# A forward scan on VectorE in place of carried products for the message sums of a graph network's first phase

### Which function is being tuned?

```python
edge_index = jnp.stack([src, dst])
h = jnp.maximum(_layernorm(x, axis=-1), 0.0)
x = x + _L0_gnn_ref(h, edge_index, L0_gnn_W, L0_gnn_b, L0_gnn_prelu_a)
h = jnp.maximum(_layernorm(x, axis=-1), 0.0)
x = x + _L1_gnn_ref(h, edge_index, edge_weight, L1_gnn_W, L1_gnn_b)
...

def _L0_gnn_ref(x, edge_index, W, b, prelu_a):      # loops added: src, dst
    deg = jax.ops.segment_sum(jnp.ones_like(dst, dtype=x.dtype), dst, num_segments=N)
    dinv = jnp.where(deg > 0, jax.lax.rsqrt(deg), 0.0)
    norm = dinv[src] * dinv[dst]
    xw = x @ W
    msgs = xw[src] * norm[:, None]
    agg = jax.ops.segment_sum(msgs, dst, num_segments=N) + b
    return jnp.where(agg >= 0, agg, prelu_a * agg)
```

### What does the change do?

The blocks' messages and self rows are now only turned by products with the identity into `psA`; no product with `S0` and no carry remains in this phase. VectorE sums them along the free axis by a scan, state = mask * state + turned message, from `psA` into `AT`, with the last column of the group before as its start. The mask (`f5`, zero where a new destination begins) is loaded for each group by a broadcast from DRAM to 128 partitions, 252 KB, and the self rows are scaled by zero except in the last slot of a destination. The edge product gets a PSUM bank of its own (`psQ`). For the first dense half ScalarE forms both parts of the parametric relu, and VectorE joins them from SBUF in one pass; the second half stays as it was. ScalarE's order for a group is new: all four blocks' edge rows stand together at its head. The selection matrix is still formed. Names of semaphores that only change with this are left out of the diff.

```diff
@@ -457,7 +457,8 @@
         dve.tensor_copy(kp.wcol[:, :], t[:, 5, :])
         dve.tensor_copy(kp.srci[:, :], t[:, 6, :])
         done(dve.tensor_scalar(kp.dsti[:, :], t[:, 0, :], 0.0, None, ALU.max))
-        dve.tensor_tensor(kp.dinv2[:, :], kp.dinvc[:, :], kp.dinvc[:, :], ALU.mult)
+        done(dve.tensor_tensor(kp.dinv2[:, :], kp.dinvc[:, :], kp.dinvc[:, :], ALU.mult))
+        dve.tensor_tensor(kp.dinv2[:, :], kp.dinv2[:, :], kp.lastc[:, :], ALU.mult)
         dve.wait_ge(s_w, 16 * (8 + GT))
         dve.tensor_copy(kp.w1t[:, :], psC[:, 512:640])
         dve.tensor_scalar(kp.nb0[:, :], kp.b0[:, :], -1.0, None, ALU.mult)
@@ -710,13 +711,14 @@
 
     Xs, Xd, irs, ird = kp.Xs, kp.Xd, kp.irs, kp.ird
     Xo = [sb(f"xo{i}", [RW, GT, 128]) for i in range(2)]
+    fr = [sb(f"fr{i}", [128, W4]) for i in range(2)]
     dr = [sb(f"dr{i}", [RW, W4]) for i in range(2)]
     dd = [sb(f"dd{i}", [RW, GT]) for i in range(2)]
     sc = [sb(f"sc{i}", [RW, 2 * GT]) for i in range(2)]
     bi = [sb(f"bi{i}", [RW, 2 * GT]) for i in range(2)]
     M = [sb(f"m{i}", [RW, GT, 128]) for i in range(2)]
     Hd = [sb(f"hd{i}", [RW, GT, 128]) for i in range(2)]
-    AT = sb("at", [128, GT, RW])
+    AT = [sb(f"at{i}", [128, W4]) for i in range(2)]
     Re = sb("re", [128, GT, RW])
     Qe = sb("qe", [128, GT, RW])
 
@@ -728,7 +730,7 @@
     psT = [m.ps(f"t{i}", [128, 512]) for i in range(2)]
     psZ = m.ps("z", [128, 512])
     psB = m.ps("b", [128, 512])
-    psC = m.ps("carry", [128, 512])
+    psQ = m.ps("edge_product", [128, 512])
     psA = m.ps("agg", [128, 512])
     psY = m.ps("y", [128, 512])
     psE = m.ps("e", [128, 512])
@@ -793,6 +795,12 @@
                     gate(kp, sp, e_s0, t - 1)
                 sp.dma_start(dr[r][:, :].rearrange("p (k j) -> p k j", k=GT),
                              T["dr"][bass.ds(t * GT, GT), :].partition_broadcast(RW)).then_inc(e_dr[r], 16)
+            if there(t, NGE):
+                r = u % 2
+                if not before(t, 2):
+                    gate(kp, sp, e_at, t - 1)
+                sp.dma_start(fr[r][:, :].rearrange("p (k j) -> p k j", k=GT),
+                             T["f5"][bass.ds(t * GT, GT), :].partition_broadcast(128)).then_inc(e_fr[r], 16)
 
         load(0, 0)
 
@@ -919,17 +927,31 @@
                 ins = dve.tensor_scalar(kp.select(t, q), dr[r][:, q * RW:(q + 1) * RW], kp.dcol[:, k], None, ALU.is_equal)
             ins.then_inc(e_s0, 1)
 
+        def summed(g, r):
+            if there(g, NGE):
+                dve.wait_ge(e_fr[r], landed(g, r, 2))
+                dve.wait_ge(e_a, g + 1)
+                if not before(g, 2):
+                    dve.wait_ge(e_y, g - 1)
+                if not before(g, 1):
+                    dve.wait_ge(e_at, g)
+                init = 0.0 if before(g, 1) else AT[1 - r][:, W4 - 1:W4]
+                dve.tensor_tensor_scan(AT[r][:, :], fr[r][:, :], psA[:, 0:W4], init, ALU.mult, ALU.add).then_inc(e_at, 1)
+
         def dense_prelu(t, u):
             for h in range(2):
                 g = 2 * t + h
-                if there(g, XG):
-                    z = (psZ, psY)[h]
+                if there(g, XG) and h == 0:
+                    dve.wait_ge(s_q[h], t + 1)
+                    dve.scalar_tensor_tensor(feat(Rp[h], g), feat(Qp[h], g), kp.oma[:, 0:1], feat(Rp[h], g),
+                                             ALU.mult, ALU.add).then_inc(s_p[h], 1)
+                if there(g, XG) and h == 1:
                     dve.wait_ge(s_z, g + 1)
                     if not before(g, 2):
                         dve.wait_ge(s_b, g - 1)
-                    dve.tensor_scalar(feat(Qp[h], g), featps(z, g), kp.nb0[:, 0:1], kp.noma[:, 0:1], ALU.min, ALU.mult).then_inc(s_q[h], 1)
+                    dve.tensor_scalar(feat(Qp[h], g), featps(psY, g), kp.nb0[:, 0:1], kp.noma[:, 0:1], ALU.min, ALU.mult).then_inc(s_q[h], 1)
                     dve.wait_ge(s_q[h], t + 1)
-                    dve.scalar_tensor_tensor(feat(Rp[h], g), feat(Qp[h], g), kp.low0[:, 0:1], featps(z, g),
+                    dve.scalar_tensor_tensor(feat(Rp[h], g), feat(Qp[h], g), kp.low0[:, 0:1], featps(psY, g),
                                              ALU.add, ALU.add).then_inc(s_p[h], 1)
 
         def dense_x(t, u, h):
@@ -957,6 +979,7 @@
                 if not before(g2, 2):
                     dve.wait_ge(e_s1[u2 % 2], landed(g2 - 2, u2 % 2, 2))
                 dve.tensor_tensor(Xo[u2 % 2][:, :, :], Xd[u2][:, :, :], psE[0:RW, :].rearrange("p (q d) -> p q d", q=GT), ALU.add).then_inc(e_x1, 1)
+            summed(t - 1, (u - 1) % 2)
             dense_x(g2, u2, 1)
             select(t, u)
             dense_prelu(t - 1, (u - 1) % 4)
@@ -965,17 +988,6 @@
 
     @block.scalar
     def _(act):
-        def carry(g, r, q):
-            if not there(g, NGE):
-                return
-            act.wait_ge(e_m, g * GT + q + 1)
-            if before(g, 1) and q == 0:
-                act.activation(M[r][0:1, q, :], kp.zrow[0:1, 0:128], ACT.Copy).then_inc(e_ci, 1)
-                return
-            act.wait_ge(e_co, g * GT + q)
-            o = 128 * ((q + GT - 1) % GT)
-            act.activation(M[r][0:1, q, :], psC[0:1, o:o + 128], ACT.Copy).then_inc(e_ci, 1)
-
         def ht(t, h):
             g = 2 * t + h
             if there(g, XG):
@@ -983,6 +995,16 @@
                 if not before(g, 2):
                     act.wait_ge(s_z, g - 1)
                 act.activation(feat(HTr[h], g), featps(psT[h], g), ACT.Copy).then_inc(s_ht, 1)
+
+        def parts(t, h):
+            g = 2 * t + h
+            if there(g, XG):
+                z = (psZ, psY)[h]
+                act.wait_ge(s_z, g + 1)
+                if not before(g, 2):
+                    act.wait_ge(s_b, g - 1)
+                act.activation(feat(Rp[h], g), featps(z, g), ACT.Identity, bias=kp.b01[:, 0:1])
+                act.activation(feat(Qp[h], g), featps(z, g), ACT.Relu, bias=kp.nb0[:, 0:1], scale=-1.0).then_inc(s_q[h], 1)
 
         def rows(t, u, h):
             g, r = 2 * t + h, u % 2
@@ -1012,34 +1034,24 @@
 
         def body(t, u):
             g1, s1, r1 = t - 1, (u - 1) % 4, (u - 1) % 2
-            edge_rows(g1, s1, 0)
-            carry(g1, r1, 0)
+            for q in range(GT):
+                edge_rows(g1, s1, q)
             g2 = t - 2
             if there(g2, NGE):
                 act.wait_ge(e_y, g2 + 1)
                 if not before(g2, 1):
                     act.wait_ge(e_b, g2)
-                z = psY[:, 0:W4].rearrange("p (q e) -> p q e", q=GT)
+                z = psQ[:, 0:W4].rearrange("p (q e) -> p q e", q=GT)
                 act.activation(Re[:, :, :], z, ACT.Identity, bias=kp.b01[:, 0:1])
                 act.activation(Qe[:, :, :], z, ACT.Relu, bias=kp.nb0[:, 0:1], scale=-1.0).then_inc(e_q, 1)
             ht(g1, 0)
-            edge_rows(g1, s1, 1)
-            carry(g1, r1, 1)
             ht(g1, 1)
-            edge_rows(g1, s1, 2)
-            carry(g1, r1, 2)
             if there(t, NGE):
                 r = u % 2
                 act.wait_ge(s_mv, t + 1)
                 act.activation(sd[r][:, :], mv[r][:, :, 1], ACT.Sqrt, bias=kp.eps[:, 0:1], scale=1.0 / D).then_inc(s_sd, 1)
-            edge_rows(g1, s1, 3)
-            carry(g1, r1, 3)
+            parts(g1, 0)
             rows(t, u, 0)
-            if there(g1, NGE):
-                act.wait_ge(e_a, g1 + 1)
-                if not before(g1, 1):
-                    act.wait_ge(e_y, g1)
-                act.activation(AT[:, :, :], psA[:, 0:W4].rearrange("p (q e) -> p q e", q=GT), ACT.Copy).then_inc(e_at, 1)
             rows(t, u, 1)
 
         steps(act, NGE, 3, 2, body)
@@ -1063,9 +1075,7 @@
             if there(g, XG):
                 pe.wait_ge(s_ht, g + 1)
                 if not before(g, 2):
-                    pe.wait_ge(s_p[h], t)
-                if h == 1 and not before(t, 1):
-                    pe.wait_ge(e_q, t)
+                    pe.wait_ge((s_q, s_p)[h][h], t)
                 pe.matmul(featps((psZ, psY)[h], g), kp.w0[:, :], feat(HTr[h], g), start=True, stop=True).then_inc(s_z, 1)
 
         def back(t, h):
@@ -1079,32 +1089,26 @@
                     ins = pe.transpose(psB[0:p, q * 128:(q + 1) * 128], Rp[h][:, q, 0:p], kp.ident[:, :])
                 ins.then_inc(s_b, 1)
 
-        def sums(t, r, q):
+        def turned(t, r):
             if not there(t, NGE):
                 return
-            if q == 0:
-                pe.wait_ge(e_s0, t + 1)
-                if not before(t, 1):
-                    pe.wait_ge(e_at, t)
-            pe.wait_ge(e_hd, t * GT + q + 1)
-            gate(kp, pe, e_ci, t * GT + q + 1)
-            s0 = kp.select(t, q)
-            pe.matmul(psC[0:RW, 128 * q:128 * (q + 1)], s0, M[r][:, q, :], start=True, stop=True).then_inc(e_co, 1)
-            ag = psA[:, q * RW:(q + 1) * RW]
-            pe.matmul(ag, M[r][:, q, :], s0, start=True, stop=False)
```

(28 more changed lines are left out.)

### What does the profiler show before the change?

One profiled execution on the slowest core, in us unless ns is written; L12 is line 12 of the kernel. 1 busy time (PEld: TensorE's weight loads), 2 busy tenths in 40 slices (PEclk: granted clock), 3 DMA queues, 4 the chain that ended last, 5 costly groups with the idle time before them and its releaser, 6 DMA issues. The chain is left out here.

```text
span 2750.4 us, 48401 instructions
## 1 busy us (share of the span) xinstructions
PE 1966.8 (72%) x9715; PEld 1365.5 (50%) x9715; DVE 2074.4 (75%) x8060; ACT 1685.9 (61%) x4132; POOL 1311.8 (48%) x1309
## 2 busy tenths in 40 slices
PE   2445557777777366655888499766666599999996
PEld 1124446666666355555888344333333255555553
DVE  6855568888887699977887588677888577777773
ACT  2644557777776377767999144389998244444442
POOL 5755554555452676627776000000000477777773
PEclk9868787777777688887999599989999799999998
DMA  6989985555553488865676344289998644555550
GB/s 120 207 140 166 156 167 153 154 155 153 154 153 106 128 221 225 219 189 159 196 198 175 73 130 130 73 251 304 305 305 289 149 97 106 110 113 111 111 111 25
DMA packets 555256, 446.10 MB, mean 162 GB/s; under 512 B 103667, under 2 KB 464034, under 8 KB 555104
## 3 DMA queue, kind: packets, MB, share of 16 engines
q1 hardware_dynamic: 488992, 368.09, 51.3%
q0 software_dynamic: 59840, 74.08, 11.9%
q10 hardware_dynamic: 6272, 2.06, 0.5%
HBM read 288.86 MB, written 185.03 MB: 172 GB/s over the span
## 5 line engine op out<-in xcount | busy, mean ns | idle before, releaser
L2360 POOL DMA_INDIRECT mlp_bx<-t_X,k_bslot x2 | 2.0, 1013 | 611.7 <-POOLq L2627 611.4
L521 POOL DMA_INDIRECT second_xs<-t_XX,second_irs x200 | 204.6, 1023 | 125.0 <-issue 50.0
L521 POOL DMA_INDIRECT a_xd<-in_x_dram,a_ird x152 | 152.4, 1003 | 229.6 <-DVE first_xo L959 193.3
L2371 POOL DMA_INDIRECT mlp_xs<-t_X,mlp_irs x200 | 222.9, 1114 | 78.7 <-issue 56.2
L2378 POOL DMA_INDIRECT out_dram<-mlp_ou,mlp_iro x200 | 206.7, 1034 | 83.1 <-issue 70.6
L521 POOL DMA_INDIRECT project_xs<-t_XX,project_irs x200 | 200.6, 1003 | 64.4 <-issue 60.9
L2419 DVE TENSOR_TENSOR_SCAN mlp_ms<-mlp_fm,mlp_ms,mlp_mm 128x500 f32<-128x500 f32 x98 | 123.5, 1260 | 119.0 <-ACT mlp_mm L2495 117.2
L1125 PE MATMUL first_ps_y<-first_at,k_w 128*128 128x504 f32 x100 | 91.1, 1009 | 147.9 <-DVE first_rp L932 147.2
L2245 PE MATMUL x_ps_o<-x_ht,x_wd 128*128 128x512 f32 (+1 forms) x198 | 117.1, 675 | 96.6 <-DVE x_ht L2145 80.6
L2555 PE MATMUL mlp_ps_m<-mlp_e,mlp_wn 128*128 128x504 f32 x400 | 185.3, 586 | 0.0
L2542 PE MATMUL mlp_ps_e<-mlp_h,mlp_we 128*128 128x504 f32 x400 | 180.5, 595 | 5.1 <-DMA mlp_b<-in_L_gnn_b_n_dram 3.7
(11 more groups left out here) (405 smaller groups left out, 6516.1 us busy)
## 6 DMA issues: line engine op xcount, KB each, us to landing
first_x<-in_x_dram SPq DMA_DIRECT2D x97, 256.0 KB, 4.4
t_XX<-first_x SPq DMA_DIRECT2D x97, 256.0 KB, 2.5
project_x<-t_XX SPq DMA_DIRECT2D x97, 256.0 KB, 3.5
x_x<-t_XX SPq DMA_DIRECT2D x97, 256.0 KB, 4.4
t_X<-x_x SPq DMA_DIRECT2D x97, 256.0 KB, 4.0
out_dram<-x_ou SPq DMA_DIRECT2D x97, 256.0 KB, 4.6
t_XR<-in_x_dram SPq DMA_DIRECT2D x23, 1000.0 KB
t_G<-second_g SPq DMA_DIRECT2D x50, 267.8 KB
```

Of the source, the lines that this page charges most:

```text
L521: pool.indirect_dma_start(dst[:, q, lo:hi], None, table, bass.IndirectOffsetOnAxis(ap=idx[:, q:q + 1], axis=0)).then_inc(s_rows, 16)
L2371: pool.indirect_dma_start(Xs[u][:, q, :], None, T["X3"], bass.IndirectOffsetOnAxis(ap=irs[u][:, q:q + 1], axis=0)).then_inc(s_rows[u], 16)
```

### What were the times without the change?

| what | value |
|---|---|
| time, median of 3 (lowest to highest) | 2743.97 us (2709.45 to 2748.63) |
| profiled execution: time, span | 2751.88 us, 2750.4 us |
| PE busy | 1966.8 us (72%) |
| PE weight load busy | 1365.5 us (50%) |
| DVE (VectorE) busy | 2074.4 us (75%) |
| ACT (ScalarE) busy | 1685.9 us (61%) |
| POOL (GpSimd) busy | 1311.8 us (48%) |
| edge products of the first phase start | 181.2 to 898.1 us |

### What was expected?

The prediction took VectorE to set the later groups and the DMA engines to be nearly full in the first 13: 2744 us, less 56 us over some 36 later groups, plus 14 us for mask loads, about 2702 us, between 2666 and 2738.

### What happened to the run time?

Faster: a run takes 2.3% less time than it did.

The changed kernel took 2674.5 us (median of 10 runs, 2671.07 to 2679.89) against 2742.94 us before (10 runs, 2709.45 to 2748.63): a ratio of 0.9769 with a 95% interval of 0.9738 to 0.9801. The profiled execution spans 2678.3 us, against 2750.4 us. The profiled execution of the kernel before (2751.88 us) was slower than each of its ten timed runs, so the two traces differ by a little more than the medians do (72.1 us for 68.4 us).

A forecast was written before the change was run, and what follows sets the result against it.

The forecast's parts named there:

- VectorE sets the later groups, and its waits go: Later groups of the first phase: VectorE sets the 13.65 us; waits of 1.15 and 1.01 us should nearly go.
- The waits hang on the carried chain as well as on the late edge product: Later groups: both VectorE waits, 1.15 and 1.01 us, hang on ScalarE's carry copies and TensorE's late edge product.
- VectorE's own work, 11.5 us before and 11.9 us after: Later groups: VectorE's work without waits rises from about 11.5 to 11.9 us a group.
- The extra 0.2 us of waits: Later groups: about 12.1 us a group forecast, beside 11.9 us of VectorE's own work; waits nearly gone.
- The scan at 1.20 us, the pass at 0.81 us: VectorE, each group: one 128x504 scan added at 1.20 us, one pass for the first product's parts removed at 0.81 us.
- The first 13 groups lose 12 to 15 us to the mask's load: Early groups, DMA busy 0.94: 252 KB more a group costs 0.9 us, about 12 to 15 us over the stretch.
- ScalarE with eight edge rows ahead of the rest might hold VectorE: Later groups, other side: VectorE waits 2.5 us more, group 14.6 us, kernel 2792 us; slower by over 2%: chance 0.07.

The follow-up runs named there:

- the scan alone: Changed kernel with the parts of the first dense product formed by VectorE again; scan, own bank and order stay: 2682.23 us, ratio 0.9855.

### Why was the prediction right in its direction and too small in its size?

**The main cause.** The later 36 groups of the first phase fell from 13.64 to 11.27 us each, 85 us in all. Before, TensorE stood idle for 3.13 us in such a group, because the edge product shared a PSUM bank with the second dense half and had to wait for VectorE's last pass of the group. Behind that idle time its granted clock was at the lower level: the edge product took 2.02 us, the turn-back products of the first half 1.06 us in place of 0.60 us, and VectorE waited for them. The two engines took turns: 9.0 us of TensorE from the edge product to the end of the last turn-back product, then 4.5 us of VectorE to the end of its last pass, then the next edge product, 13.65 us in all. The idle time is the time of VectorE's four relu passes, and what the low clock lengthened is TensorE's 9.0 us. The change gives the edge product its own bank and a place ahead of VectorE's last passes; TensorE idles 0.85 us there, the clock in the window from 580 to 660 us is 1.00 in place of 0.76, and VectorE waits for nothing. Three runs show it. With the shared bank put back into the changed kernel, so that the edge product waited for VectorE's last pass again, and all else of the change kept, a group took 13.59 us again at a clock of 0.76. With 18 products that nothing reads filling TensorE's idle time in the kernel before, and nothing else changed, TensorE's part fell to 6.5 us and a group to 11.91 us at a clock of 1.00, and the kernel took 0.9824 of its time (0.9772 to 0.9877). With ScalarE's carry copies left out of the kernel before, a group stayed at 13.63 us.

How much of the 85 us the clock gives in the changed kernel, and how much the early place, no run divides. The 18 products raised the clock, left the edge product in its place and gave 1.7 of the 2.4 us a group. The changed kernel with one more relu pass on VectorE had the early place and a clock of only 0.91, single edge products took up to 2.05 us, and VectorE was full all the same, so there the lower level held nothing up.

The Trainium skill, on its page "TensorE: Matmul & The Clock Gate", in the section "HAM oscillation — how this bites in real kernels", tells of loops that idle TensorE in each pass and so start each pass at the lower level again. The later groups agree, though the wait is for VectorE and not for a DMA as in the page's kernel: the edge product took 2.02 us behind 3.13 us of idle time and 1.11 us behind 0.85 us. The idle time ahead of it does not decide by itself: in an early group of the kernel before the same product took 1.08 us behind 3.13 us (at 385.68).

Point by point:

- **VectorE sets the later groups, and its waits go: right after the change.** It is busy 78.55 of 80 us there, and the group's time is its work; before, VectorE and TensorE in turn set it. With the pass that ScalarE had taken over put back on VectorE, the group became 0.83 us longer (12.10 us), as a full engine should show.
- **The waits hang on the carried chain as well as on the late edge product: half wrong.** The copies of the carry cost nothing (13.63 us without them): VectorE's wait for the root went with them, and others of 0.68 and 0.42 us came in its place. The late edge product was the cause, and the prediction named it; it did not see that the low clock made TensorE's part 2.5 us longer (9.0 for 6.5 us), though the window of before showed a clock of 0.76.
- **VectorE's own work, 11.5 us before and 11.9 us after: mis-sized, and this is why 56 us were forecast where 85 us came.** The 11.5 us were 13.65 us less the two waits in brackets, 1.15 and 1.01 us. Worked back from the full engine it is 11.27 + 0.84 - 1.18 = 10.93 us, so the group of before held 2.7 us of waiting. From start to start the first wait shows as 1.33 us in place of 0.12 us, the second as 1.70 us in place of 0.60 us: 2.3 us where the brackets say 2.16 us, and small gaps elsewhere make up the rest. The busy time of the window before, 64.86 of 80 us, is 11.07 us a group and would have come nearer.
- **The extra 0.2 us of waits that the forecast of 12.1 us left in: wrong.** None is left.
- **The scan at 1.20 us, the pass at 0.81 us: right.** The scan lasts 1.25 us and holds VectorE for 1.18 us.
- **The first 13 groups lose 12 to 15 us to the mask's load: right in kind, mis-sized.** From the start of group 0 to that of group 13 the traces differ by 20.8 us, and the DMA share goes from 0.94 to 1.01. Among four kernels on one chip the two with the load need 1.3 us a group more than the two without, where 0.9 us were forecast. Those were worked out at the rate of the later stretch, near 300 GB/s; at the early stretch's own, 157 GB/s at a share of 0.94 and so near 167 GB/s, 252 KB are 1.5 us, about 20 us over 13 groups (an estimate from the window of before). With the load taken down to one partition, a group took 0.4 us more than in a kernel without it, on another chip.
- **ScalarE with eight edge rows ahead of the rest might hold VectorE: did not happen.** ScalarE is busy 68.58 of 80 us and VectorE has no wait on it.

The total came out at 2674.5 us where 2702 us were forecast: a gain of 85 us for 56 us in the later groups, a loss of about 20 us for 14 us in the early ones, and about 4 us less at each end of the phase, which the sum did not have and no run explains. The larger early loss hid a part of the error of the later groups. The ratio of 0.9769 lies past the 2% within which the forecast expected it (a chance of 0.63, against 0.30 for faster), and its interval reaches 0.9801.

**What the parts are worth.** ScalarE's parts put alone into the kernel before, with carry, shared bank and no mask load, gave 2626.65 us, a ratio of 0.9653 (0.9635 to 0.9672), where the scan alone gave 0.9855 (0.9838 to 0.9871) on the same chip. The pass less on VectorE cut TensorE's idle time to 2.29 us, and the clock stood at 0.91; a group took 10.99 us and ScalarE was full. The scan brings VectorE 1.18 us of work a group and a load into a stretch that the DMA engines set; for this outcome it was not needed.

### What carries over to other kernels?

When an engine waits for a TensorE product, read the granted clock of that stretch and compare one product's time at two places of the loop: if the same product takes twice as long behind an idle gap, fill the gap with products that nothing reads and see whether the loop gets shorter; here neither the busy shares nor the chain of copies said so. Look also for two engines that take turns, each starting just as the other ends: their parts add up, and a wait removed outside of the two buys nothing. A PSUM bank shared by two products ties the second to the reader of the first; that can place TensorE's idle time at the worst point of the loop. Size an engine's own work from the distances between starts in a group, not from its period less the waits that the trace puts in brackets.

### What did the runs show of the hardware that was not expected?

The idle time just ahead of a product did not fix its clock. With ScalarE's parts alone, behind 2.29 us the edge product took 2.01 us in one group (at 599.14) and 1.08 us in the next (at 610.77). In the kernel before, behind 3.13 us, it took 2.02 us in the later groups and 1.08 us in an early one (at 385.68). With the scan, the own bank and all relu passes on VectorE, it took 2.05 us behind 0.37 us (at 623.70). And work that nothing reads shortened a kernel: 18 products added to each group took it from 13.64 to 11.91 us.
